# First phase of a two-layer transformer kernel: order of the x transpositions, of the weight turns and refills, and place of the second expert weight

## What was changed

- In each step SyncE issues the transpositions of the next tile of x (`turn_x`) before it issues the load of a later tile (`load_x`), where the load came first.
- The transposition of a W0 part (`turn_w0`) is issued one step later, and the refill of the raw weight buffers (`load_prep`) one step later, after `store_x1`; every weight part now brings W0 and Wa alone.
- Wb is loaded in one go at the end of the first phase: five parts after tile 30 of x is stored, three (into memory that the products of the last batch read) after the last product. ScalarE forms its high parts before `go` (five) and after the first key of head 0 (three); VectorE forms its low parts between the operations of head 0, the last in the iteration of head 1.
- From `PREP` on, VectorE rounds the next tile of x before the statistics and the maximum of others, and ScalarE squares a tile a step later.
- The reload of x from scratch is issued in steps 31 and 32, `go` does not wait for the last store, and the quantising of head 2 moves two chunks later in head 0, its transposition behind those of chunks 0 to 6.

```diff
@@ SyncE
             def load_prep(r):
                 if r < 2:
                     sp.wait_ge(st_red.sem, st_red.at(2 * KB - 1))
                     sp.wait_ge(c_q.sem, c_q.at(TILES - 1))
+                    if r == 1:
+                        sp.wait_ge(c_fill.sem, c_fill.at(TILES - 1))
                 else:
-                    sp.wait_ge(w_lo_set.sem, w_lo_set.at(r - 2))
+                    sp.wait_ge(wa_lo_set.sem, wa_lo_set.at(r - 2))
                     sp.wait_ge(w_tern.sem, w_tern.at(r - 2))
-                if r == KB // 2 + 1:
-                    sp.wait_ge(x1_out.sem, x1_out.at(PREP_TILES[-1]))
-                    sp.wait_ge(e_sq.sem, e_sq.at(PREP_TILES[-1]))
-                for kind in range(3):
+                for kind in range(2):
                     sp.dma_start(weight_slot(raw(kind, r), kind), weight_tile(kind, r)).then_inc(wp_in[r % 2].sem, 16)
+
+            def load_wb(r):
+                sp.dma_start(WB_RAW[r], weight_tile(2, r)).then_inc(wb_in[r].sem, 16)
...
             for j in range(FIRST, LAST + 1):
-                if is_x(j + 5) and j + 5 > 3:
-                    load_x(j + 5)
                 if is_c(j + C_MAX + 1, C_RING):
                     load_c(j + C_MAX + 1)
                 for t in stats_of(j + 1):
                     load_stat(t)
                 if is_x(j + 1) and j + 1 >= X_EARLY:
                     turn_x(j + 1)
-                if PREP <= j < PREP + KB:
-                    turn_w0(j - PREP)
+                if is_x(j + 5) and j + 5 > 3:
+                    load_x(j + 5)
+                if PREP < j <= PREP + KB:
+                    turn_w0(j - PREP - 1)
+                if j == TILES - 1:
+                    sp.wait_ge(x1_out.sem, x1_out.at(TILES - 3))
+                    for n in range(3):
+                        sp.dma_start(X2[n][:], rows(x1_rows, n)).then_inc(xa_in[n].sem, 16)
+                if j == TILES:
+                    sp.wait_ge(x1_out.sem, x1_out.at(TILES - 2))
+                    sp.wait_ge(e_sq.sem, e_sq.at(TILES - 2))
+                    sp.wait_ge(x_q.sem, x_q.at(TILES - 1))
+                    for r in range(5):
+                        load_wb(r)
                 if is_x(j - 1):
                     store_x1(j - 1)
                 if SUM_FROM - 1 <= j < SUM_FROM + KB:
                     load_sum(j - SUM_FROM + 1)
-                for r in range(KB):
-                    late = 1 if r % 2 and r > KB // 2 else 2
-                    if j == PREP - late + r:
-                        load_prep(r)
+                if j in (PREP - 2, PREP - 1):
+                    load_prep(j - PREP + 2)
+                if PREP + 1 <= j < PREP - 1 + KB:
+                    load_prep(j - PREP + 1)
 
             sp.wait_ge(x1_out.sem, x1_out.at(TILES - 1))
-            for n in range(3):
-                sp.dma_start(X2[n][:], rows(x1_rows, n)).then_inc(xa_in[n].sem, 16)
-            sp.wait_ge(w_lo_set.sem, w_lo_set.at(KB - 1))
             sp.dma_start(KX[:], rows(c_rows, 0)).then_inc(kx_in.sem, 16)
+            sp.wait_ge(mm1.sem, mm1.at(TILES - 1))
+            for r in range(5, KB):
+                load_wb(r)
             sp.wait_ge(go.sem, 1)
...
                 turn_probs(0, c)
                 if c == 1:
                     load_k(2)
-                if c == 5:
-                    turn_quantised(2)
+            turn_quantised(2)
@@ ScalarE
             def weight_high(r):
                 act.wait_ge(wp_in[r % 2].sem, wp_in[r % 2].at(r // 2))
-                if r >= KB // 2:
-                    act.wait_ge(w_lo_set.sem, w_lo_set.at(KB // 2 - 1))
                 act.activation(raw(0, r), raw(0, r), ACT.Identity, scale=winv[:]).then_inc(w_n.sem, 1)
-                act.activation(wa_hi[:, r, :], raw(1, r), ACT.Identity, scale=wamp[:, 0:1]).then_inc(w_hi_set.sem, 1)
-                act.activation(wb_hi[:, r, :], raw(2, r), ACT.Identity, scale=wamp[:, 1:2]).then_inc(w_hi_set.sem, 1)
+                act.activation(wa_hi[:, r, :], raw(1, r), ACT.Identity, scale=wamp[:, 0:1]).then_inc(wa_hi_set.sem, 1)
+
+            def output_high(r):
+                act.wait_ge(wb_in[r].sem, wb_in[r].at(0))
+                act.activation(wb_hi[:, r, :], WB_RAW[r], ACT.Identity, scale=wamp[:, 1:2]).then_inc(wb_hi_set.sem, 1)
...
+                if j > PREP and is_x(j - 2):
+                    x1_square(j - 2)
                 if is_x(j + 2) and j + 2 >= X_EARLY:
                     x_scale(j + 2)
...
-                if is_x(j - 1):
+                if is_x(j - 1) and j < PREP:
                     x1_square(j - 1)
 
+            for r in range(5):
+                output_high(r)
             act.wait_ge(go.sem, 1)
...
             key_high(0)
+            for r in range(5, KB):
+                output_high(r)
             key_high(1)
@@ TensorE, output
                     if h == 0:
+                        if n == 0:
+                            pe.wait_ge(wb_lo_set.sem, wb_lo_set.at(KB - 1))
                         pe.wait_ge(h_turned.sem, h_turned.at(n))
@@ VectorE
             def weight_low(r):
-                dve.wait_ge(w_hi_set.sem, w_hi_set.at(r))
-                for kind, t, hi, col in ((1, wa_lo, wa_hi, 0), (2, wb_lo, wb_hi, 1)):
-                    dve.scalar_tensor_tensor(out=t[:, r, :], in0=raw(kind, r), scalar=wamp[:, col:col + 1], in1=hi[:, r, :],
-                                             op0=ALU.mult, op1=ALU.subtract).then_inc(w_lo_set.sem, 1)
+                dve.wait_ge(wa_hi_set.sem, wa_hi_set.at(r))
+                dve.scalar_tensor_tensor(out=wa_lo[:, r, :], in0=raw(1, r), scalar=wamp[:, 0:1], in1=wa_hi[:, r, :],
+                                         op0=ALU.mult, op1=ALU.subtract).then_inc(wa_lo_set.sem, 1)
+
+            def output_low(r):
+                dve.wait_ge(wb_hi_set.sem, wb_hi_set.at(r))
+                dve.scalar_tensor_tensor(out=wb_lo[:, r, :], in0=WB_RAW[r], scalar=wamp[:, 1:2], in1=wb_hi[:, r, :],
+                                         op0=ALU.mult, op1=ALU.subtract).then_inc(wb_lo_set.sem, 1)
+
+            def round_x(n):
+                x_mask(n)
+                x_step(n)
+                x_add(n)
...
                 if PREP < j <= PREP + KB:
                     ternary_round(j - PREP - 1)
                     weight_low(j - PREP - 1)
+                if next_x and j >= PREP:
+                    round_x(j + 2)
                 if is_x(j + 4) and j + 4 >= X_EARLY:
                     x_stats(j + 4)
...
-                if next_x:
-                    x_mask(j + 2)
-                    x_step(j + 2)
-                    x_add(j + 2)
+                if next_x and j < PREP:
+                    round_x(j + 2)
...
-            dve.wait_ge(w_lo_set.sem, w_lo_set.at(KB - 1))
+            dve.wait_ge(wa_lo_set.sem, wa_lo_set.at(KB - 1))
             dve.wait_ge(w_turned.sem, w_turned.at(KB - 1))
-            dve.wait_ge(x1_out.sem, x1_out.at(TILES - 1))
             dve.tensor_copy(gmax[:], gq[:]).then_inc(go.sem, 1)
...
             quantise_full(1)
             key_low(0)
             quantise_round(1)
+            for r in range(2):
+                output_low(r)
             for h in range(2):
                 finish_x2_half(0, h)
+            output_low(2)
             finish_x2(1)
             row_maxima(0, 0)
             row_maxima(0, 1)
+            output_low(3)
             for c in range(2, KB):
                 row_maxima(0, c)
                 prob_low(0, c - 2)
                 if c == 2:
                     key_low(1)
-                if c == 4:
+                if 3 <= c < 6:
+                    output_low(c + 2)
+                if c == 6:
                     quantise_full(2)
-                if c == 5:
+                if c == 7:
                     quantise_round(2)
             prob_low(0, KB - 2)
             for n in range(1, TILES + 2):
...
                     stats_x3(n - 1, 0)
+                if n == 1:
+                    output_low(4)
```

More of the change, by code:

```diff
@@ L55 @@
 X_EARLY = 2
-PREP_TILES = (25, 26, 27)
 FILL = 2.0 ** 8
@@ L135, in flamingo_two_layers @@
         WST = [slot[11], slot[12]]
-        RAW = [slot[11][:], slot[12][:], slot[3][:]]
         ident = slot[13][:, 0:P]
@@ L144, in flamingo_two_layers @@
         CQ = lo_hi(rings[2][:, 3])
-        RAW_EARLY = [rings[1][:, 2], rings[1][:, 3], rings[2][:, 2]]
-        RAW_LATE = [XP[tile % X_RING] for tile in PREP_TILES]
+        RAW = ((slot[11][:], slot[12][:]), (rings[2][:, 2], rings[2][:, 3]))
+        WB_RAW = [XP[25 % X_RING], XP[26 % X_RING], XP[27 % X_RING], XS, slot[4][:]]
+        WB_RAW += [quarters(probs[:].bitcast(F32))[:, i] for i in range(5, KB)]
         def raw(kind, r):
-            if r % 2 == 0:
-                return RAW[kind]
-            return (RAW_EARLY if r < KB // 2 else RAW_LATE)[kind]
+            return RAW[r % 2][kind]
         w_both = [wa_both[:], probs[:].rearrange("p (t k n) -> p t k n", t=2, k=KB)]
@@ L256, in flamingo_two_layers @@
         wf_root = signal("wf_root")
```

(5 more changed lines are left out.)

## The computation

```python
# x [4,1024,1024], ctx [4,1024,1024]; L0_ffn_weight [1024,1024]; Wa [8,1024,128], Wb [8,128,1024]
x = x + tanh(g_xattn[0]) * fp8_quantised_product(layernorm(x), ctx)          # phase 1, scratch x1
x = x + tanh(g_ffn[0]) * (quant8(rms_norm(layernorm(x))) @ ternary(W0).T) * w_scale
#   quant8 needs one maximum over all of x; ternary needs mean(|W0|)
x = x + tanh(g_xattn[1]) * attention(layernorm(x), ctx, ctx)                 # 32 heads of 128 rows
x = x + tanh(g_ffn[1]) * mixture(layernorm(x))   # top 2 of 8 experts: sum_e comb[e] * (x @ Wa[e] @ Wb[e])
```

## Where the time went without the edit

| what | before |
|---|---|
| median of 3 runs | 2051.4 us (2051.24 to 2055.72) |
| profiled execution | 2054.94 us, span 2053.2 us |
| granted TensorE clock, mean | 0.982 |
| PE busy | 1860.5 us (91%) |
| DVE busy | 1541.4 us (75%) |
| ACT busy | 1264.4 us (62%) |
| POOL busy | 768.7 us (37%) |
| DMA | 340.50 MB, mean 166 GB/s |

### Profiler output for the unedited kernel

One profiled execution on the slowest core, in us unless ns is written; L12 is line 12 of the kernel. 1 busy time (PEld: TensorE's weight loads), 2 busy tenths in 40 slices (PEclk: granted clock), 3 DMA queues, 4 the chain that ended last, 5 costly groups with the idle time before them and its releaser, 6 DMA issues.

```text
span 2053.2 us, 26463 instructions
## 1 busy us (share of the span) xinstructions
PE 1860.5 (91%) x8968; PEld 838.4 (41%) x8968; DVE 1541.4 (75%) x2386; ACT 1264.4 (62%) x2045; POOL 768.7 (37%) x1100
## 2 busy tenths in 40 slices
PE   0599999886799999999999999999999999999997
PEld 0244444332244444444444444444444444444443
DVE  7898899886767776777777777777777777777662
ACT  3688889763665555565665655556656656656560
POOL 3555556431433333333333333333333333333320
PEclk9999999997899999999999999999999999999999
DMA  9566867776778888788878878887888788788773
GB/s 192 157 190 184 221 193 193 209 212 188 145 143 164 163 166 159 149 162 165 166 157 169 166 158 161 158 170 154 160 165 168 158 166 169 154 165 170 136 136 72
DMA packets 923975, 340.50 MB, mean 166 GB/s; under 512 B 849728, under 2 KB 898880, under 8 KB 923840
## 3 DMA queue, kind: packets, MB, share of 16 engines
q1 hardware_dynamic: 923840, 338.81, 77.5%
HBM read 93.36 MB, written 33.55 MB: 62 GB/s over the span
## 4 chain that ended last, share of the span: by engine, by line
DVE 24%; ACT 21%; issue 18%; POOL 10%; PE 6%; DMA 5%; SPq 1%; ACTq 0%; DVEq 0%; POOLq 0%
ACT slot L867 9%; DVE tiny L1544 7%; ACT arena L854 6%; POOL tiny L698 5%; DVE tiny L1198 4%; POOL tiny L696 4%; DMA probs<-slot 3%; DVE slot L1549 3%; ACT tiny L846 3%; DVE arena L1559 2%; ACT slot L891 2%; DVE slot L1517 2%; DMA slot<-slot 2%; PE sc L1002 1%; DVE slot L1606 1%
## 5 line engine op out<-in xcount | busy, mean ns | idle before, releaser
L1549 DVE SCALAR_TENSOR_TENSOR slot<-arena,tiny,slot 128x1024 f16<-128x1024 f32 x256 | 328.2, 1283 | 306.9 <-ACT slot L867 306.7
L867 ACT ACTIVATE slot<-arena,tiny 128x1024 f16<-128x1024 f32 x256 | 293.6, 1147 | 173.5 <-POOL tiny L698 155.8
L1063 PE MATMUL sc<-arena,slot 128*128 128x512 f16 x1536 | 373.7, 384 | 16.4 <-ACT arena L854 14.9
L696 POOL TENSOR_SCALAR tiny<-tiny 128x1 f32<-128x1 f32 x256 | 98.4, 385 | 688.7 <-ACT arena L854 688.7
L1544 DVE TENSOR_REDUCE tiny<-sc 128x1 f32<-128x1024 f32 x256 | 306.3, 1206 | 14.3 <-PE sc L1063 14.0
L854 ACT ACTIVATE arena<-sc,tiny,head_tab 128x1024 f32<-128x1024 f32 x256 | 308.2, 1204 | 8.6
L846 ACT ACTIVATE tiny<-tiny,head_tab 128x1 f32<-128x1 f32 x256 | 73.9, 289 | 336.8 <-DVE tiny L1544 336.8
L1063 PEld LDWEIGHTS sc<-arena,slot 128*128 128x128 f16 x1536 | 150.3, 98 | 204.0 <-ACT arena L854 17.2
L1084 PE MATMUL accs<-probs,arena 128*128 128x512 f16 x512 | 194.8, 380 | 16.3 <-issue 14.3
L1002 PE MATMUL sc<-probs,slot 128*128 128x512 f16 x768 | 178.3, 393 | 24.3 <-DMA slot<-slot 22.0
L1043 PE MATMUL accs<-wb_hi,slot 128*128 128x512 f16 x512 | 194.2, 379 | 2.4 <-DMA slot<-slot 2.4
(11 more groups left out here) (217 smaller groups left out, 2890.1 us busy)
## 6 DMA issues: line engine op xcount, KB each, us to landing
arena<-in_x SPq DMA_DIRECT2D x32, 512.0 KB, 4.3
x_scratch<-arena SPq DMA_DIRECT2D x32, 512.0 KB, 3.2
slot<-x_scratch SPq DMA_DIRECT2D x32, 512.0 KB, 3.9
slot<-in_ctx SPq DMA_DIRECT2D x32, 512.0 KB, 4.2
out<-arena SPq DMA_DIRECT2D x31, 512.0 KB, 3.4
slot<-in_L_ffn_Wa SPq DMA_DIRECT2D x12, 512.0 KB, 4.6
slot<-in_L_ffn_Wb SPq DMA_DIRECT2D x12, 512.0 KB, 5.6
wb_hi<-in_ctx SPq DMA_DIRECT2D x64, 64.0 KB, 2.3
```

The costliest lines, as they stand in the source:

```text
L867: act.activation(high, full, ACT.Identity, scale=rinv[c % 4][:]).then_inc(s_ph.sem, 1)
L1063: mm = pe.matmul(sc[:, c % 2, h * HALF:(h + 1) * HALF], q[i][:, c * P:(c + 1) * P], k[j][:, h * HALF:(h + 1) * HALF], start=start, stop=stop)
L1549: dve.scalar_tensor_tensor(out=low, in0=full, scalar=rinv[c % 4][:], in1=high, op0=ALU.mult, op1=ALU.subtract).then_inc(s_pl.sem, 1)
```

## A guess before measuring

VectorE was taken to pace the first phase's last steps, then SyncE's queue order to stall TensorE before tile 30. Terms -8 - 9 - 2 + 4 + 2 = -13 us gave about 2038 us, range 2029 to 2048.

## On the chip

About level: a run takes 0.33% less time than it did.

The kernel after takes 2044.81 us (median of 12 runs, 2043.08 to 2047.26) against 2052.22 us (median of 12, 2046.16 to 2056.53): ratio 0.9967, 95% interval 0.9959 to 0.9974. It is 7.4 us faster by the medians and 6.8 by the ratio, where 13 had been forecast (2038 us). The profiled executions, 2045.3 us of span against 2053.2, differ by 7.9 us, so their traces can be compared stretch by stretch; single executions of one kernel spread over 4 to 10 us, and differences of 2 or 3 us in one stretch are read with that in mind.

The account below looks back on a forecast made before the run.

Parts of the forecast that it names:

- the order in the early steps: First phase, earlier steps: issuing transpositions ahead of the x loads may save 2 us.
- the Wb loads at the end of the phase: End of first phase: 4 MB run ahead of last store, first key and head 0's first transposition, costing 2 us.
- The steps of the last eight: Last steps of first phase: without a Wb part, five VectorE-bound steps gain 1.6 us each, 8 us.
- The stall in front of tile 30: Late first phase: TensorE's 8.97 us idle behind six weight loads in SyncE's queue should vanish, saving 9 us.
- Wb's low parts in head 0: Head 0: eight low parts, about 10 us of VectorE, move in; two or three fit into waits; 4 us charged.
- The rival outcome: Head 0: ScalarE and VectorE wait for late Wb parts, only 9 us saved ahead, 2062 us; slower given 0.04.

Follow-up runs that it names:

- short low parts: Kernel after, each low part of Wb formed for only 8 of 1024 columns, expert products reading the high part instead: 2039.54 us, ratio 0.9934 to the kernel before.

## Afterwards

### Why the prediction was wrong in size though right in direction

**The main cause of the outcome.** The kernel is 7.4 us faster (2044.8 against 2052.2 us) because SyncE issues the transpositions of the next x tile ahead of a later x load; that order alone, put into the kernel before, gives 2042.1 us, and taken out of the kernel after it leaves 2058.0. Everything else in the change together makes the kernel slower by 5.1 us (2058.0 against 2052.9, ratio 1.0025, interval 1.0013 to 1.0037): it gains 13.8 us in the last eight steps and costs 9.1 us at the turn of the phases plus 6.8 us in heads 0 and 1, and some us behind head 2 that are not explained. Two terms of the forecast failed most: the order in the early steps, put at 2 us and worth 13, and the Wb loads at the end of the phase, put at 2 us of cost and measured at 9.1. The gain stayed below the 13 us forecast since the costs, put at 6 us in all, were 15.9.

**The order of the queue in the early steps, forecast to save 2 us: this step failed most.** It is worth 13 us there. From tile 0 to tile 22 the kernel before takes 270.4 us, with this order alone 257.5, with the whole change 257.4, and with the whole change but this order 270.6. In the time it is 10.8 us by the medians (8.4 by the ratio) when put in alone, and 13.2 when taken out of the kernel after. The forecast gave no working for its 2 us. The load waits for the store of a tile seven earlier, it stood in a queue that runs in program order, and behind it stood eight context loads (5.05 us of issue), then the transpositions, then the next store. So the store went out late behind the transpositions, and the next load waited for it (a store issued at 146.4 us, the load at 149.7, the following transpositions at 155.8): a ring through the queue, as the trace reads; that the order is the cause is shown by the two runs. At tile 5 it made a step of 20.4 us where the others take 11.4; with the new order the same step takes 15.3. The waits of TensorE that the trace lists, 6.1 us for transpositions up to tile 22, show less than half of it. Between tiles 0 and 22 TensorE was idle for 13.6 us before and for 7.1 with the order alone, and it was busy for 256.8 instead of 250.4 us on the same products, at a mean granted clock of 0.98 instead of 1.00: after a wait of 3.13 us, 24 products took 7.04 us that otherwise take 5.34.

**The steps of the last eight, forecast to save 1.6 us in each of five, 8 us, since VectorE sets their pace.** Right in kind, too large in size: three steps (to tiles 24 to 26) went from 13.9 to 13.0 us, the fourth from 12.3 to 11.4, 0.9 in each, and the fifth from 12.3 to 10.6, 5.0 us in all. The forecast took the whole of VectorE's saving for the step's. VectorE's busy time in a step fell by 1.8 us (13.52 to 11.74), and it now has 1.3 us of slack in a step of 13.0: it no longer sets the pace alone, and in each of two steps it stands 0.9 us waiting for the tile that ScalarE has scaled. The step before these five grew from 12.6 to 15.4 us, with TensorE busy throughout.

**The stall in front of tile 30, forecast to vanish and to give 9 us.** It vanished: TensorE, idle for 8.97 us before the change, is busy 22.23 of the last 23.2 us, and the last three steps are 11.5 us shorter. Both of these terms together were forecast at 17 us and measured 13.8 (99.7 us from tile 22 to tile 31 instead of 113.5). With the early order alone the stall stayed, 10.0 us, so this gain belongs to the rest of the change: the later refills and W0 turns, the earlier rounding, and Wb's absence. These were not tried apart.

**The Wb loads at the end of the phase, charged with 2 us.** They cost 9.1. The transposition that starts head 0 was issued 4.8 us after its data were ready and took 7.3 us instead of 3.05. With seven eighths of the Wb bytes left out, the stretch from the last tile to the first ternary product fell from 22.9 to 13.9 us, its length before the change, and the time to 2038.8 us; with only the wait in SyncE's order moved away, the transposition went out at once and the stretch was still 20.2 us. It is 4 MB ahead of one small transfer on engines that already move 290 GB/s. The forecast named the 4 MB and the transfers behind them, but did not divide them by a rate: 4.19 MB at 290 GB/s are 14.5 us of a stretch that had been 13.8 us long. The Trainium skill, DMA: Bandwidth & Descriptors, section "Queues, rings and completion order", says that each DMA engine takes the descriptors of one issuing engine's ring in their order. The trace agrees: issued without waiting, the transposition had 9.5 us up to its product with all of Wb ahead, and 3.2 us with an eighth.

**Wb's low parts in head 0, charged with 4 us.** Heads 0 and 1 lost 6.8 us (88.2 instead of 81.4). Almost leaving out the low parts gave back 4.7, so the charge was near for what they cost; the other 2.1 us had no term in the forecast. With the order of the queue alone, and nothing moved in the heads, they took 80.1 us, so single executions differ here by a us or so. Quantising head 2 later was suspected for the rest; put back at its old place it changed the stretch by 0.5 us (87.7), and its transposition, issued at 528.1 us behind those of two chunks, was still late for a first row maximum of head 1 at 529.4 us; before the change it was issued 4.7 us ahead of it. Whether it costs the last 2.1 us once the low parts are gone was not tried.

**The rival outcome,** a kernel slower at 2062 us because ScalarE and VectorE wait in head 0 for Wb parts that land late, did not come. Up to the first ternary product ScalarE waited 5.7 us for Wb parts in all, VectorE not at all, and with the splits kept and the bytes cut to an eighth the turn had its old length. Without the order of the queue the kernel was slower, at 2058 us, but by the terms above and not by this wait.

**The sum, and its luck.** Forecast were -8, -9, -2, +4 and +2 us. From tile 0 to the first row maximum of head 2 the traces show -13.8 for the first two together, -13.0, +6.8 and +9.1, and 0.2 between the first ternary product and head 0: 10.7 us gained. That this is near 13 is luck. The gain in the early steps was put 11 us too low, the two costs together 9.9 us too low, and the gain of the last eight steps 3.2 us too high.

**What stays open.** From the first row maximum of head 31 to the end the profiled execution after took 95.9 us, before 90.9:

```profile
1962.30:2053.20 90.90, 77.85 (x379) 34.36 (x377) 40.41 (x68) 28.85 (x42) 12.96 (x32) 0.98 0.50 101
```

```profile
1949.40:2045.30 95.90, 82.85 (x380) 35.64 (x378) 40.59 (x68) 28.90 (x42) 13.01 (x32) 0.93 0.48 96
```

These are busy times by stage, of the kernel before and of the kernel after; the work is the same and the granted clock is 0.98 against 0.93. The code in that stretch is the same in all eight kernels, except that with short low parts the expert products read the high part twice. The two that leave Wb where it was had 90.9 and 91.1 us, the five that move it, with its low parts in full, 92.6 to 95.9 us (granted clock 0.93 to 0.96), and the one with short low parts 91.3 us. That is one execution of each, so whether these 2 to 5 us belong to the change or to the clock of the execution is open, and no run shows how the change would cause them. With them, with 2.1 us more between head 2 and head 31 (1368.0 against 1365.9 us) and with the 4.3 us at tile 0, the terms add up to the 7.9 us between the two profiled executions.

### What to carry to other kernels

In a queue that issues in program order, ask of each entry that waits what stands behind it, and whether its wait depends on something that the entries behind it delay; put what the busiest engine needs next ahead of what is needed four steps later. When loads are moved to the quiet end of a phase, divide their bytes by the rate that the profile shows there and compare with the length of the gap: here 14.5 us of transfers went into 13.8 us that already held the first transfers of the next phase. A gain of 31 us in one phase is worth what is left where the next phase is in step again, so read landmarks well behind the change, too.

### What the runs showed of the hardware

A transposition of 128x1024 float16 values took 3.05 us from issue to landing where the DMA engines moved 141 GB/s meanwhile, and 7.34 us behind three Wb parts and the end of five more, where they moved 329. TensorE's granted clock was 0.50 (1.2 GHz) from 468.0 to 480.6 us, where it had nothing to do, and the first 16 products after a wait of 3.80 us took 6.11 us where the same 16 took 3.63 after 1.83 us. In the first phase 24 products took 7.04 us after a wait of 3.13 us, and 5.34 without one. So these waits cost their own length and 1.7 to 2.5 us of slower products behind them; from tile 0 to tile 22, the order of one queue cost 6.5 us of idle time and 6.4 us of longer busy time.
